# Nine buffers for raw W1, kept weight tiles, aligned columns and another order of the first loads in a gated shift-sum and FFN kernel

## The chip, the cores and the metric

The kernel runs on the 8 cores of one Trainium2 chip, each on its own slice of the tokens, with no exchange between them. The metric is the device time in microseconds of the slowest core. Each core has TensorE (PE, matmuls into the PSUM banks), VectorE (DVE), ScalarE (ACT), GpSimd (POOL) and SyncE (SP, which here only issues DMAs). Every engine works through its own instructions in order and waits on semaphores; a DMA that an engine issues waits in that engine's order too.

## The reference

Two sequences of 8192 tokens with 1024 features. The first layer is a gated sum of shifted values between layer norms, the second an FFN with a product of tokens added to its weights:

```python
x = x + LN(attn(LN(x)));  x = x + LN(ffn(LN(x)))
def attn(x):                                   # n = 9: no shift, and 8 shifts
    v = x @ value_W.T                          # 1024 x 1024
    gates = sigmoid(x @ gate_W.T)              # 9 x 1024 columns
    out = sum_k roll(v, -s_k) * gates[k]
    return LN(out) * gamma + beta
def ffn(x):                                    # H = 4096
    lt = x[:, 1:17]; even = lt[:, ::2]; odd = lt[:, 1::2]
    W1x = W1 + scale * outer(even[:4], odd[:4]); W2x = W2 + scale * outer(even[4:], odd[4:])
    return gelu(x @ W1x.T + b1) @ W2x.T + b2
```

## The kernel before

Each core owns 2048 tokens. It computes values and gates transposed (features on partitions, tokens along the row) for two halves of the tokens: half A, 1168 columns in y1A with the halo and the 16 tokens that the FFN's product needs, and half B, 1088 columns in y1B. For each half there are 8 blocks of 128 features (`dgi`), and for each block 10 groups: one of value weights and nine of gate weights. The group g (0 to 159) has one weight tile of 128 x 1024, cast to bf16 by a DMA that POOL issues (`load_w`, L582) into one of 11 buffers wb. A group is 8 steps (ko) of three matmuls in half A and two in half B (`group`, L784) into one of two G tensors of three PSUM banks; the evictions are ACT's (sigmoid into gb, a copy for the values), the products and sums DVE's (`unit`, L959 and L968). A unit U is a pair of gate groups.

The first block (groups 0 to 9) is done in three passes over parts of the columns (`first_group`, L766, with `early_group`, L752), since its tokens are still being normed: `load_x` (L314) on SP's queue brings 128 rows of x, DVE takes their statistics (`l1`, L903 to L907), POOL the mean and the reciprocal deviation (L559 to L570), ACT norms (`l1_norm`, L1186), PE transposes (`fill_l1`, L717) and ACT copies into y1A (`l1_evict`, L1199).

During half B other work is woven in by hand, at fixed groups: DVE norms earlier tiles (`step_a` to `step_e`), ACT sends them to y2T by a DMA transpose (`y2_turn`, L1276), and DVE adds the product term to the W1 weights in 32 blocks, two after every second unit from U = 50 (`w1_block`, L1026). The raw f32 block i comes by `load_w1` (L388), from SP's queue, into `HX[i % 3]`:

```python
if i >= 3:
    e.wait_ge(s_w1u, i - 2)
e.dma_start(HX[i % 3][:, :], w1_d.ap()[i, :, :]).then_inc(s_w1s[i % 3], 16)
```

In the same queue stand the loads of an_d and xo (`load_ca` L347, `load_cx` L359), which wait for y2T transposes, and the stores. Then the FFN runs in four blocks of 512 tokens: `hidden` (L836) and `output` (L864); W2's blocks are prepared during the first one (L1041). The second layer's norm of each output tile is `out_stats`, `out_norm` (L1396) and `out_add` (L1066), and `output` of tile i waits for `out_add(i - 2)`.

## Time and profile before

| | |
|---|---|
| median of 3 runs | 1065.4 us (1065.02 to 1068.04) |
| profiled execution | 1071.18 us |
| its span, slowest core (core 1) | 1069.6 us; the cores lie at 1055.1 to 1069.6 |
| PE busy | 1030.7 us, 96% |
| DVE busy | 642.6 us, 60% |
| ACT busy | 379.8 us, 36% |
| POOL busy | 269.9 us, 25% |
| moved by DMA | 150.19 MB |

The span goes from the first to the last instruction of a core. The profiled execution's own time is 1.6 us more than its span. A busy PE is not a PE at its peak, since matmuls are pipelined; the distance from start to start tells more than the duration of one.

### The profile page before, as it was taken

Reading aid. Unit: us, or ns where it says so; the run is one execution under the profiler, and the core shown is the slowest. Engines: PE = TensorE matmul, PEld = TensorE weight load, DVE = VectorE, ACT = ScalarE, POOL = GpSimd, SP = SyncE. Lnnn points to the kernel's source line nnn. Section 1 sums busy time; section 2 is a strip of 40 time slices with the busy share of each in tenths; the row PEclk is TensorE's granted clock in tenths of the full one; section 3 lists DMA queues with packets and bytes.
Section 4 is the critical chain, followed back from the end, with each engine's and each line's share of the span. In section 5 each row is a group of like instructions: output and inputs, shape, how many; then the busy total and the mean of one; then the engine's idle time right before and its main releaser. Section 6 shows DMA issues by size and latency. Waiting matters only on the chain.

```text
span 1069.6 us, 15659 instructions; the slowest of 8 cores (1055.1 to 1069.6 us)
## 1 busy us (share of the span) xinstructions
PE 1030.7 (96%) x5464; PEld 530.1 (50%) x5464; DVE 642.6 (60%) x700; ACT 379.8 (36%) x482; POOL 269.9 (25%) x437
## 2 busy tenths in 40 slices
PE   3999999999999999989898999999999999999997
PEld 2566666666664444444343444444444444444444
DVE  3747555755665899695969899665453454320033
ACT  4634444535443453332332344103420243023200
POOL 5333223312211454340523100321320122110010
PEclk9999999999999999999999999999999999999999
DMA  9698999986999789799695769455332234210012
GB/s 213 146 180 138 129 114 148 119 126 96 122 107 186 125 142 182 184 191 220 151 238 159 240 196 342 156 150 185 115 123 79 99 99 119 79 60 21 1 59 79
DMA packets 106765, 150.19 MB, mean 140 GB/s; under 512 B 48120, under 2 KB 64504, under 8 KB 106688
## 3 DMA queue, kind: packets, MB, share of 16 engines
q0 software_dynamic: 23040, 41.95, 29.1%
q1 hardware_dynamic: 41408, 96.74, 28.7%
q10 hardware_dynamic: 42240, 10.49, 8.3%
q8 instruction: 45, 0.74, 0.3%
q14 instruction: 32, 0.26, 0.1%
HBM read 155.36 MB, written 25.26 MB: 169 GB/s over the span
## 4 chain that ended last, share of the span: by engine, by line
PE 73%; DMA 10%; DVE 8%; issue 4%; POOL 3%; ACT 1%; SPq 0%; DVEq 0%; ACTq 0%; POOLq 0%
PE G L784 30%; PE Hp L836 20%; PE Op L864 20%; DMA y2T<-Sb 6%; DMA HX<-w 3%; DVE gb L959 2%; DVE acc L968 1%; PE G L766 1%; DMA xs<-xin 1%; POOL chs L559 1%; POOL chs L570 1%; DVE w1t L1026 1%; DVE bnb L903 1%; POOL chs L563 1%; DVE bnb L904 1%
## 5 line engine op out<-in xcount | busy, mean ns | idle before, releaser
L784 PE MATMUL G<-y1B,wb 128*128 128x512 bf16 x1280 | 280.1, 380 | 9.9 <-ACT gb L1331 7.1
L784 PE MATMUL G<-y1A,wb 128*128 128x347 bf16 (+1 forms) x1680 | 253.7, 313 | 0.0
L836 PE MATMUL Hp<-y2T,w1t 128*128 128x512 bf16 x1024 | 222.5, 379 | 0.0
L864 PE MATMUL Op<-w2t,h 128*128 128x512 bf16 x992 | 214.8, 379 | 0.0
L784 PEld LDWEIGHTS G<-y1A,wb 128*128 128x128 bf16 x1680 | 163.5, 97 | 90.0
L784 PEld LDWEIGHTS G<-y1B,wb 128*128 128x128 bf16 x1280 | 125.1, 98 | 161.2 <-issue 14.7
L959 DVE TENSOR_TENSOR gb<-gb,v 128x2048 f32<-128x2048 f32 x60 | 137.3, 2288 | 85.3 <-ACT gb L1328 73.1
L836 PEld LDWEIGHTS Hp<-y2T,w1t 128*128 128x128 bf16 x1024 | 100.0, 98 | 120.9 <-issue 1.3
L968 DVE TENSOR_TENSOR acc<-acc,gb 128x1024 f32<-128x1024 f32 (+1 forms) x120 | 149.7, 1248 | 16.6 <-DVE gb L959 5.5
L864 PEld LDWEIGHTS Op<-w2t,h 128*128 128x128 bf16 x992 | 97.1, 98 | 117.0
L582 POOL DMA_DIRECT2D wb<-wg x160 | 88.0, 552 | 253.7 <-PE G L784 241.9
L1390 ACT ACTIVATE h<-Hp,b1c 128x512 bf16<-128x512 f32 x128 | 88.0, 687 | 145.2 <-PE Hp L836 145.2
L1331 ACT ACTIVATE gb<-G 128x1024 f32<-128x1024 f32 x72 | 73.6, 1025 | 158.3 <-PE G L784 116.8
L559 POOL TENSOR_SCALAR chs<-chs,cst 128x1 f32<-128x1 f32 (+1 forms) x51 | 43.3, 848 | 269.7 <-DVE chs L907 269.7
L1328 ACT ACTIVATE gb<-G 128x1041 f32<-128x1041 f32 x63 | 65.5, 1040 | 126.5 <-PE G L784 126.5
L1053 DVE TENSOR_TENSOR Op<-Op,S 128x512 f32<-128x512 f32 x30 | 20.9, 696 | 116.8 <-PE Op L864 116.8
L1396 ACT ACTIVATE Op<-Op,ots 128x1024 f32<-128x1024 f32 x15 | 17.7, 1177 | 116.0 <-POOL ots L610 116.0
L559 POOL TENSOR_SCALAR ots<-ots,cst 128x1 f32<-128x1 f32 x16 | 4.7, 296 | 201.2 <-DVE ots L1061 189.3
L1066 DVE TENSOR_TENSOR S<-S,Op 128x1024 f32<-128x1024 f32 x15 | 18.3, 1220 | 51.7 <-ACT Op L1396 47.2
L1263 ACT ACTIVATE Sb<-S,chs 128x1024 bf16<-128x1024 f32 x16 | 19.8, 1236 | 70.2 <-POOL chs L570 70.2
L1005 DVE SCALAR_TENSOR_TENSOR S<-S,chs,S 128x1024 f32<-128x1024 f32 (+1 forms) x17 | 21.8, 1282 | 38.0 <-DMA S<-xo 33.1
L563 POOL TENSOR_TENSOR chs<-chs,cst 128x1 f32<-128x1 f32 (+1 forms) x51 | 40.8, 799 | 7.6
(109 smaller groups left out, 653.4 us busy)
## 6 DMA issues: line engine op xcount, KB each, us to landing
wb<-wg POOLq DMA_DIRECT2D x160, 256.0 KB, 7.8
HX<-w SPq DMA_DIRECT2D x36, 512.0 KB, 8.3
xs<-xin SPq DMA_DIRECT2D x17, 512.0 KB, 7.2
an_d<-an SPq DMA_DIRECT2D x16, 512.0 KB, 5.9
S<-xo SPq DMA_DIRECT2D x16, 512.0 KB, 4.2
S<-an_d SPq DMA_DIRECT2D x16, 512.0 KB, 4.6
x_d<-S SPq DMA_DIRECT2D x16, 512.0 KB, 3.0
S<-x_d SPq DMA_DIRECT2D x16, 512.0 KB, 3.2
```

The lines of the kernel that those rows point to most:

```text
L559: e.tensor_scalar(st[0:n, c + 3:c + 4], st[0:n, c + 1:c + 2], cst[0:n, 0:1], None, ADD).then_inc(s_pl, 1)
L563: return e.tensor_tensor(st[0:n, c + 2:c + 3], st[0:n, c + 3:c + 4], cst[0:n, 1:2], POW)
L582: e.dma_start(wb[g % NW][:, :], wg_d.ap()[g % 80, :, :]).then_inc(s_w[g % NW], 16)
L784: t = e.matmul(G[g % 2][:, b * 512:b * 512 + n], wb[g % NW][:, ko * 128:(ko + 1) * 128], src[:, ko * w + c:ko * w + c + n], start=(ko == 0 ...
L836: t = e.matmul(Hp[m % 3][:, :], w1t[:, ko * H + mg * 128:ko * H + (mg + 1) * 128], y2T[b % 2][:, ko * 512:(ko + 1) * 512], start=(ko == 0) ...
L864: t = e.matmul(Op[i % 2][:, oh * 512:(oh + 1) * 512], h[:, ko * 512 + sub * 128:ko * 512 + (sub + 1) * 128], _ap(w2t, oh * 16384 + ko % 8 ...
L959: t = e.tensor_tensor(gp, gp, _ap(vv, 32 - s, [[WB, 128], [2 * s, 2], [1, 1024]]), MUL)
L968: e.tensor_tensor(a[:, 0:w], a[:, 0:w], gt[:, q * GW:q * GW + w], ADD).then_inc(s_add, 1)
L1005: e.scalar_tensor_tensor(cx[0:n, :], ca[0:n, :], st[0:n, 6:7], cx[0:n, :], MUL, ADD).then_inc(s_vd, 1)
L1328: e.activation(_ap(gb[U % 2], c, [[2 * GW, 128], [347, 3], [1, 347]]), _ap(p, 0, [[1536, 128], [512, 3], [1, 347]]), AF.Sigmoid).then_inc( ...
L1331: e.activation(gb[U % 2][:, c:c + 1024], p[:, 0:1024], AF.Sigmoid).then_inc(s_gev, 1)
L1390: e.activation(h[:, mg * 512:(mg + 1) * 512], Hp[m % 3][:, :], AF.Gelu, bias=b1c[:, mg:mg + 1]).then_inc(s_gel, 1)
```

## The change

- `W1BUF` has nine buffers for raw W1 blocks, the three HX and six R in space that half A's kept weights leave; `W1_SEQ` gives the buffer of each block, `w1_due` the place of its load in SP's queue. Four loads are issued at group 71 and five at group 91. The prepared W1 is laid out block by block.
- The weight tiles of groups 0 to 9 have buffers of their own (wk), and groups 80 to 89, which need the same tiles, load nothing.
- The chunks of half A's groups are 352, 352, 336 columns (384, 384, 400 for the values) instead of 347 (390, 390, 388); an eviction takes two instructions.
- SP's queue loads x0 to x2, and POOL's the weights and x3 to x7 in one sequence that starts when x0 has landed. The first four tiles are normed, transposed and copied in halves, ACT touches its table before, the norms and transposes of tiles 4 to 9 stand at other places, and the first block's groups use six banks in turn.
- The stores of an_d for tiles of half B write whole rows, and their loads read pieces of 512 bytes instead.
- `out_add(0)` stands before `step_a(8)`.

```diff
-GW = 1041
+GW = 1056
...
-L1_AT = [(0, 0), (0, 2), (0, 4), (1, 0), (1, 2), (1, 4)]
+L1_AT = [(0, 4), (0, 6), (0, 7), (1, 2), (1, 3), (1, 4)]
+TP_AT = [(0, 5), (0, 7), (0, 8), (1, 4), (1, 5), (1, 6)]
...
+W1_SEQ = [0, 1, 2, 8, 3, 4, 5, 6, 7, 0, 1, 2, 8, 3, 4, 5, 6, 7, 0, 1, 2, 8, 5, 6, 7, 0, 1, 2, 8, 0, 1, 2]
+def w1_prev(i):
+    return [k for k in range(i) if W1_SEQ[k] == W1_SEQ[i]][-1]
+def w1_due(n):
+    return [i for i in range(9, 32) if max(w1_prev(k) for k in range(9, i + 1)) // 2 == n]
...
+def ring(g):
+    return g - 10 if g < 80 else g - 20
+def slot(g):
+    return (ring(g) + 9) % NW
...
+        wk = [at(f"wk{i}", 40960 + 2048 * i, [128, D], BF16) for i in range(10)]
+        R = [at(f"R{i}", 40960 + 4096 * i, [128, D], F32) for i in range(6)]
...
+        W1BUF = [HX[0], HX[1], HX[2]] + R
...
-                e.dma_start(_ap(an_d, (dgi // 8) * 1024 * D + (dgi % 8) * 128,
-                                [[D, 128], [128 * D, 8], [1, 128]]),
-                            _ap(an[dgi % 2], 0, [[D, 128], [128, 8], [1, 128]])
-                            ).then_inc(s_st[dgi % 2], 16)
+                if dgi < 8:
+                    e.dma_start(_ap(an_d, dgi * 128, [[D, 128], [128 * D, 8], [1, 128]]),
+                                _ap(an[dgi % 2], 0, [[D, 128], [128, 8], [1, 128]])
+                                ).then_inc(s_st[dgi % 2], 16)
+                else:
+                    e.dma_start(_ap(an_d, dgi * 128 * D, [[D, 128], [1, D]]),
+                                an[dgi % 2][:, :]).then_inc(s_st[dgi % 2], 16)
...
-                e.dma_start(S[ca_of(j)][:, :], an_d.ap()[i * 128:(i + 1) * 128, :]).then_inc(s_ca[i % 2], 16)
+                if i < 8:
+                    e.dma_start(S[ca_of(j)][:, :],
+                                an_d.ap()[i * 128:(i + 1) * 128, :]).then_inc(s_ca[i % 2], 16)
+                else:
+                    e.dma_start(_ap(S[ca_of(j)], 0, [[D, 128], [128, 8], [1, 128]]),
+                                _ap(an_d, 8 * 128 * D + (i - 8) * 128, [[D, 128], [128 * D, 8], [1, 128]])
+                                ).then_inc(s_ca[i % 2], 16)
...
             def load_w1(i):
-                if i >= 3:
-                    e.wait_ge(s_w1u, i - 2)
-                e.dma_start(HX[i % 3][:, :], w1_d.ap()[i, :, :]).then_inc(s_w1s[i % 3], 16)
+                if 4 <= i < 9:
+                    e.wait_ge(s_gmm, 102 + 2 * (i - 4))
+                elif i >= 9:
+                    e.wait_ge(s_w1u, w1_prev(i) + 1)
+                b = W1_SEQ[i]
+                e.dma_start(W1BUF[b][:, :], w1_d.ap()[i, :, :]).then_inc(s_w1s[b], 16)
...
-            for i in range(4):
-                load_x(i)
+            for i in range(3):
+                load_x(e, i)
+            for i in range(8, 14):
+                load_x(e, i)
             e.dma_start(b1c[:, :], b1_d.ap()[:, :]).then_inc(s_b1, 16)
             e.dma_start(cst[:, 4:5], _ap(scl_d, 0, [[0, 128], [1, 1]])).then_inc(s_scl, 16)
-            for i in range(4, 14):
-                load_x(i)
...
+                if g == 71:
+                    for i in range(4):
+                        load_w1(i)
                 if g == 85:
                     load_cx(0)
-                    for i in range(3):
+                if g == 91:
+                    for i in range(4, 9):
                         load_w1(i)
...
                 for n, U in enumerate(W1_U):
-                    if g == ug(U) + 2 and U < 75:
-                        load_w1(2 * n + 3)
-                        load_w1(2 * n + 4)
+                    if g == ug(U) + 2 and U <= 75:
+                        for i in w1_due(n):
+                            load_w1(i)
...
             def load_w(g):
-                if g >= NW:
-                    e.wait_ge(s_gmm, g - NW + 21)
-                e.dma_start(wb[g % NW][:, :], wg_d.ap()[g % 80, :, :]).then_inc(s_w[g % NW], 16)
+                if g < 10:
+                    e.dma_start(wk[g][:, :], wg_d.ap()[g, :, :]).then_inc(s_wk[g], 16)
+                    return
+                if 90 <= g <= 100:
+                    e.wait_ge(s_gmm, g + 5)
+                elif g > 10:
+                    e.wait_ge(s_gmm, g + 10)
+                e.dma_start(wb[slot(g)][:, :], wg_d.ap()[g % 80, :, :]).then_inc(s_w[slot(g)], 16)
...
-            load_w(0)
...
+            e.wait_ge(s_x[0], 16)
+            load_w(0)
+            load_x(e, 3)
+            l1(0)
             load_w(1)
-            l1(0)
+            l1(1)
+            l1(2)
             load_w(2)
-            l1(1)
             load_w(3)
-            l1(2)
+            l1(3)
+            load_x(e, 4)
             load_w(4)
             load_w(5)
-            l1(3)
-            for g in range(6, 10):
+            load_x(e, 5)
+            load_w(6)
+            load_x(e, 6)
+            for g in range(7, 10):
                 load_w(g)
+            load_x(e, 7)
             for i in range(4, 10):
                 l1(i)
             for p in range(NG):
-                if p + 10 < NG:
+                if p + 10 < 80 or 100 < p + 10 < NG:
                     load_w(p + 10)
+                if 90 <= p + 15 <= 100:
+                    load_w(p + 15)
...
+            def early_l1(i):
+                half = Tb if i % 2 == 0 else Xb
+                for hb in range(2):
+                    e.wait_ge(s_l1n if hb else s_nh, i + 1)
+                    if i >= 2:
+                        e.wait_ge(s_te if hb else s_eh, i - 1)
+                    for q in range(4):
+                        c = (hb * 4 + q) * 128
+                        t = e.transpose(half[hb][:, q * 128:(q + 1) * 128], xnb[i % 2][:, c:c + 128], id_b[:, :])
+                    t.then_inc(s_tf if hb else s_th, 1)
...
                 for ko in range(KO):
-                    t = e.matmul(G[kk][:, a - c0:b - c0], wb[kk][:, ko * 128:(ko + 1) * 128],
+                    if halves and ko == 4:
+                        e.wait_ge(s_te, F["l1", 2] + 1)
+                    t = e.matmul(G[kk][:, a - c0:b - c0], wk[kk][:, ko * 128:(ko + 1) * 128],
                                  y1A[:, ko * WA + a:ko * WA + b], start=(ko == 0), stop=(ko == KO - 1))
...
-                if n >= 2:
-                    e.wait_ge(s_gev, n - 1)
+                if n >= 6:
+                    e.wait_ge(s_gev, n - 5)
+                c = n // 2 % 3 * 512
                 for ko in range(KO):
-                    t = e.matmul(G[n % 2][:, 0:b - a], wb[kk][:, ko * 128:(ko + 1) * 128],
+                    t = e.matmul(G[n % 2][:, c:c + b - a], wk[kk][:, ko * 128:(ko + 1) * 128],
                                  y1A[:, ko * WA + a:ko * WA + b], start=(ko == 0), stop=(ko == KO - 1))
                 t.then_inc(s_gmm, 1)
...
                 if kk == 0:
-                    chunks = [(0, 390), (390, 390), (780, 388)] if half == 0 else \
+                    chunks = [(0, 384), (384, 384), (768, 400)] if half == 0 else \
                         [(64, 512), (576, 512)]
                 elif half == 0:
-                    chunks = [(32, 347), (379, 347), (726, 347)]
+                    chunks = [(32, 352), (384, 352), (736, 336)]
                 else:
                     chunks = [(32, 512), (544, 512)]
-                e.wait_ge(s_w[g % NW], 16 * (g // NW + 1))
+                kept = 80 <= g < 90
+                wt = wk[kk] if kept else wb[slot(g)]
+                if not kept:
+                    e.wait_ge(s_w[slot(g)], 16 * (ring(g) // NW + 1))
                 e.wait_ge(s_gev, g + 19)
                 for ko in range(KO):
                     for b, (c, n) in enumerate(chunks):
-                        t = e.matmul(G[g % 2][:, b * 512:b * 512 + n], wb[g % NW][:, ko * 128:(ko + 1) * 128],
+                        t = e.matmul(G[g % 2][:, b * 512:b * 512 + n], wt[:, ko * 128:(ko + 1) * 128],
                                      src[:, ko * w + c:ko * w + c + n], start=(ko == 0), stop=(ko == KO - 1))
                 t.then_inc(s_gmm, 1)
...
             for i in range(3):
-                fill_l1(i)
-            e.wait_ge(s_te, F["l1", 2] + 1)
-            e.wait_ge(s_w[0], 16)
-            early_group(0, 0, 384)
-            fill_l1(3)
-            e.wait_ge(s_w[1], 16)
+                early_l1(i)
+            e.wait_ge(s_eh, 3)
+            e.wait_ge(s_wk[0], 16)
+            early_group(0, 0, 384, True)
+            early_l1(3)
+            e.wait_ge(s_wk[1], 16)
...
-                    if ps < 2 and kk in (2, 4, 6):
-                        fill_l1(4 + 3 * ps + (kk - 2) // 2)
+                    if (ps, kk) in TP_AT:
+                        fill_l1(TP_AT.index((ps, kk)) + 4)
...
+                if i >= 20:
+                    e.wait_ge(s_w1u, i - 1)
+                b = W1_SEQ[i]
+                e.wait_ge(s_w1s[b], 16 * W1_SEQ[:i + 1].count(b))
...
-                e.scalar_tensor_tensor(w1t[:, ko * H + j * D:ko * H + (j + 1) * D], row[:, :],
-                                       oddT[:, c:c + 1], HX[i % 3][:, :], MUL, ADD).then_inc(s_w1u, 1)
+                e.scalar_tensor_tensor(w1t[:, i * D:(i + 1) * D], row[:, :],
+                                       oddT[:, c:c + 1], W1BUF[b][:, :], MUL, ADD).then_inc(s_w1u, 1)
...
-            for i in range(6):
+            for i in range(5):
                 l1(i)
             for ps in range(3):
                 for u in range(5):
                     first_unit(ps, u)
-                    for i in range(6, 10):
-                        if (ps, u) == ((0, 0), (0, 1), (0, 2), (1, 0))[i - 6]:
+                    for i in range(5, 10):
+                        if (ps, u) == ((0, 1), (0, 2), (0, 4), (0, 4), (1, 0))[i - 5]:
                             l1(i)
...
             out_stats(0)
+            out_add(0)
             step_a(8)
             step_b(8)
-            out_add(0)
...
+            def early_norm(i):
+                st = l1s[i]
+                e.wait_ge(s_l1r, i + 1)
+                if i >= 2:
+                    e.wait_ge(s_tf, F["l1", i - 2] + 1)
+                for hb in range(2):
+                    c = slice(hb * 512, (hb + 1) * 512)
+                    e.activation(xnb[i % 2][:, c], xs[i][:, c], AF.Identity, bias=st[:, 4:5],
+                                 scale=st[:, 2:3]).then_inc(s_l1n if hb else s_nh, 1)
+            def early_evict(i):
+                half = Tb if i % 2 == 0 else Xb
+                for hb in range(2):
+                    e.wait_ge(s_tf if hb else s_th, i + 1)
+                    dst = _ap(y1A, hb * 4 * WA + i * 128, [[KO * WA, 128], [WA, 4], [1, 128]])
+                    e.copy(dst, _ap(half[hb], 0, [[1024, 128], [128, 4], [1, 128]])).then_inc(s_te if hb else s_eh, 1)
...
-                p = G[n % 2]
+                p = G[n % 2][:, n // 2 % 3 * 512:(n // 2 % 3 + 1) * 512]
...
-                    e.activation(_ap(gb[U % 2], c, [[2 * GW, 128], [347, 3], [1, 347]]),
-                                 _ap(p, 0, [[1536, 128], [512, 3], [1, 347]]), AF.Sigmoid).then_inc(s_gev, 1)
+                    e.activation(_ap(gb[U % 2], c, [[2 * GW, 128], [352, 2], [1, 352]]),
+                                 _ap(p, 0, [[1536, 128], [512, 2], [1, 352]]), AF.Sigmoid)
+                    e.activation(gb[U % 2][:, c + 704:c + 1040], p[:, 1024:1360], AF.Sigmoid).then_inc(s_gev, 1)
...
-            l1_norm(1)
-            l1_evict(0)
-            l1_norm(2)
-            l1_evict(1)
-            l1_evict(2)
-            l1_norm(3)
-            l1_evict(3)
+            e.wait_ge(s_const, 1)
+            e.activation(cst[:, 5:6], cst[:, 0:1], AF.Identity).then_inc(s_act, 1)
+            for i in range(4):
+                early_norm(i)
+                early_evict(i)
             for ps in range(3):
                 for kk in range(10):
                     first_evict(ps, kk)
-                    if ps < 2 and kk in (2, 4, 6):
-                        l1_evict(4 + 3 * ps + (kk - 2) // 2)
+                    if (ps, kk) in TP_AT:
+                        l1_evict(TP_AT.index((ps, kk)) + 4)
```

POOL's queue at the start of the program, before. wb are weight tiles, xs tiles of x, l1s their statistics, cst and id constants; the number behind a name's underscore only tells tensors apart.

```order
L582 DMA wb0_57<-wg 128x1024
L613 MEMSET cst_111 128x1
L614 MEMSET cst_111 128x1
L615 MEMSET cst_111 128x1
L616 MEMSET id_f_103 128x128
L618 AFFINE_SELECT id_f_103<-id_f_103 128x128
L622 CAST id_b_104<-id_f_103 128x128
L582 DMA wb1_58<-wg 128x1024
L559 TENSOR_SCALAR l1s0_117<-l1s0_117,cst_111 128x1
L563 TENSOR_TENSOR l1s0_117<-l1s0_117,cst_111 128x1
L570 TENSOR_SCALAR l1s0_117<-l1s0_117,cst_111 128x1
L582 DMA wb2_59<-wg 128x1024
```

The same place after the change; wk are the kept weight tiles.

```order
L673 MEMSET cst_127 128x1
L674 MEMSET cst_127 128x1
L675 MEMSET cst_127 128x1
L676 MEMSET id_f_119 128x128
L678 AFFINE_SELECT id_f_119<-id_f_119 128x128
L682 CAST id_b_120<-id_f_119 128x128
L637 DMA wk0_51<-wg 128x1024
L353 DMA xs3_48<-xin 128x1024
L615 TENSOR_SCALAR l1s0_133<-l1s0_133,cst_127 128x1
L619 TENSOR_TENSOR l1s0_133<-l1s0_133,cst_127 128x1
L626 TENSOR_SCALAR l1s0_133<-l1s0_133,cst_127 128x1
L637 DMA wk1_52<-wg 128x1024
```

The first weight load moved behind the constants and behind x0, and x3 stands in this queue.

ACT's queue at the start, before: the norm of a tile (L1186) and its copy from the transposes in PSUM (Tb, L1199).

```order
L1186 ACTIVATE xnb0_49<-xs0_45,l1s0_117 128x1024
L1186 ACTIVATE xnb1_50<-xs1_46,l1s1_118 128x1024
L1199 COPY y1A_44<-Tb0 128x8x128
L1186 ACTIVATE xnb0_49<-xs2_47,l1s2_119 128x1024
L1199 COPY y1A_44<-Tb1 128x8x128
```

After:

```order
L1447 ACTIVATE cst_127<-cst_127 128x1
L1290 ACTIVATE xnb0_49<-xs0_45,l1s0_133 128x512 x2
L1298 COPY y1A_44<-Tb0 128x4x128
L1298 COPY y1A_44<-Tb1 128x4x128
L1290 ACTIVATE xnb1_50<-xs1_46,l1s1_134 128x512 x2
L1298 COPY y1A_44<-Xb0 128x4x128
L1298 COPY y1A_44<-Xb1 128x4x128
L1290 ACTIVATE xnb0_49<-xs2_47,l1s2_135 128x512 x2
```

A tile's copies now stand ahead of the next tile's norm, and one instruction on a constant stands ahead of all.

SP's queue around group 105, before: the load of an_d into S1 waits for a transpose into y2T, and loads of W1 stand behind it.

```order
L363 DMA x1_d<-S2_95 128x1024
L321 DMA an_d<-an1_88 128x8x128
L347 DMA S1_94<-an_d 128x1024
L359 DMA S2_95<-xo 128x1024
L388 DMA HX2_80<-w1 128x1024
L388 DMA HX0_78<-w1 128x1024
```

After:

```order
L415 DMA x1_d<-S2_111 128x1024
L369 DMA an_d<-an1_104 128x1024
L394 DMA S1_110<-an_d 128x1024
L411 DMA S2_111<-xo 128x1024
L443 DMA HX2_96<-w1 128x1024
L443 DMA R5_66<-w1 128x1024
```

The queue's order is the same; before, the W1 loads there are those of blocks 5 and 6, after, those of blocks 11 and 12.

## Rows read from the trace of the kernel before

**Rows 1.** Spans of the cores.

```profile
core 1: 1069.6 us, clock 0.996
...
core 5: 1055.1 us, clock 0.997
```

**Rows 2.** Waits of PE on core 1: us in total, times, longest.

```profile
PE G L784 <- ACT gb L1331: 7.1, 4, 4.0
PE T L727 <- DVE acc L968: 2.9, 2, 1.8
```

**Rows 3.** PE's timeline on core 1: start us, us, instructions, idle before.

```profile
316.48 17.43 PE L784 MATMUL G<-y1B,wb 128*128 128x512 bf16 x80
...
614.79 1.89 PE L836 MATMUL Hp<-y2T,w1t 128*128 128x512 bf16 x8
...
674.57 55.42 PE L864 MATMUL Op<-w2t,h 128*128 128x512 bf16 x256
```

**Rows 4.** PE's timeline on core 5.

```profile
315.56 17.43 PE L784 MATMUL G<-y1B,wb 128*128 128x512 bf16 x80
...
599.89 1.89 PE L836 MATMUL Hp<-y2T,w1t 128*128 128x512 bf16 x8
...
658.86 27.79 PE L864 MATMUL Op<-w2t,h 128*128 128x512 bf16 x128
687.66 27.79 PE L864 MATMUL Op<-w2t,h 128*128 128x512 bf16 x128 [1.01 <-DVE S L1066]
715.28 55.42 PE L836 MATMUL Hp<-y2T,w1t 128*128 128x512 bf16 x256
770.54 55.42 PE L864 MATMUL Op<-w2t,h 128*128 128x512 bf16 x256
```

**Rows 5.** Waits of DVE on core 1, 316 to 615 us.

```profile
DVE w1t L1026 <- DMA HX<-w: 32.3, 4, 11.3
```

**Rows 6.** Waits of DVE on core 5, 316 to 615 us.

```profile
DVE w1t L1026 <- DMA HX<-w: 3.8, 2, 2.7
```

**Rows 7.** Timeline of SP's queue on core 1.

```profile
466.64 1.53 SPq L388 DMA_DIRECT2D HX<-w  x2
489.24 0.33 SPq L347 DMA_DIRECT2D S<-an_d  x1
...
490.14 0.86 SPq L388 DMA_DIRECT2D HX<-w  x2
```

**Rows 8.** DVE's timeline on core 1.

```profile
502.82 1.29 DVE L1026 SCALAR_TENSOR_TENSOR w1t<-HX,oddT,HX 128x1024 bf16<-128x1024 f32 x1 [11.33 <-DMA HX<-w]
```

**Rows 9.** PE's timeline on core 1, half A.

```profile
62.99 253.65 PE L784 MATMUL G<-y1A,wb 128*128 128x390 bf16 x1680
...
104.39 30.29 PE L784 MATMUL G<-y1A,wb 128*128 128x347 bf16 x202
```

**Rows 10.** PE's timeline on core 1, first pass.

```profile
27.84 3.19 PE L766 MATMUL G<-y1A,wb 128*128 128x448 bf16 x16
30.87 0.61 PE L717 MATMUL Tb<-id_b,xnb 128*128 128x128 bf16 x8
```

**Rows 11.** Timeline of the start on core 1, three engines.

```profile
9.74 1.28 ACT L1186 ACT_TABLE_LOAD   x1 [9.74 <-POOL l1s L570]
...
12.13 0.69 DVE L903 BATCH_NORM_STATS2 bnb<-xs 128x6 f32<-128x512 f32 x1 [2.08 <-DMA xs<-xin]
...
19.45 2.72 PE L752 MATMUL G<-y1A,wb 128*128 128x384 bf16 x8 [1.35 <-ACT y1A L1199]
```

**Rows 12.** Busy time by stretch: PE, PEld, DVE, ACT, POOL, PE clock, DMA share, GB/s.

```profile
28.00:36.00 8.00, 8.00 (x56) 4.59 (x54) 6.18 (x11) 7.04 (x10) 2.96 (x4) 1.00 0.97 198
```

**Rows 13.** DMA issues of the page: KB each, us to landing; then DVE on core 5.

```profile
an_d<-an SPq DMA_DIRECT2D x16, 512.0 KB, 5.9
...
S<-an_d SPq DMA_DIRECT2D x16, 512.0 KB, 4.6
...
789.98 1.22 DVE L1066 TENSOR_TENSOR S<-S,Op 128x1024 f32<-128x1024 f32 x1 [3.48 <-ACT Op L1396]
```

66 lines of the change are left out of this document (38 added, 28 removed).

## The prediction

> **What bounds the kernel now.** I read first the spans of the cores. The time is that of the slowest one, and the cores differ: core 1 takes 1069.6 us, core 5 takes 1055.1 [rows 1]. Both run the same program at the same granted clock, so 14 us of core 1 are waits that core 5 doesn't have. TensorE (PE) is busy for 96% of the span, so I asked for its waits: on core 1, the largest after the start are 7.1 us behind ACT's evictions of G and 2.9 behind DVE's sums [rows 2]. PE's own timeline places them. On core 1 the second half of the gate matmuls runs from 316.48 to 614.79, 298.3 us; on core 5 from 315.56 to 599.89, 284.3 us [rows 3, 4]. The first FFN block takes 59.8 us on core 1 (614.79 to 674.57), 59.0 on core 5 (599.89 to 658.86).
>
> The waits of DVE in that half give the cause: 32.3 us in 4 waits of the W1 block (L1026) for the DMA into HX on core 1, against 3.8 us in 2 on core 5 [rows 5, 6]. DVE is in order, so the sums of the gate units queue behind it, then ACT's evictions, then PE. SyncE's queue shows why the DMA is late: it issues two W1 loads at 466.64, then nothing until 489.24, because the next entry, S<-an_d, waits for a DMA transpose of y2T; the W1 loads behind it go out at 490.14, and DVE, idle for 11.33 us, gets its block at 502.82 [rows 7, 8]. With three HX buffers the loads are issued at most three blocks ahead.
>
> Two smaller costs lie elsewhere. The first half issues 1680 matmuls from 62.99 to 316.48 [rows 9, 3], and the start shows PE without a matmul of G until 19.45 [rows 11].
>
> **The change part by part.** All sums are against the profiled execution: 1071.2 us for a span of 1069.6 on core 1, so 1.6 us lie around the span. The median of the runs shown is 1065.4, 5.8 us less: what the slowest core waits for differs from run to run.
>
> *Nine buffers for raw W1.* The work on DVE is the same, 32 blocks. The order of SyncE still has the load of S from an_d ahead of the W1 loads, but those are now nine blocks ahead for the blocks 9 to 21 and seven for 22 to 28. A unit with two blocks comes every 4 groups of 3.45 us (16 matmuls of 215.8 ns; [rows 4]: 256 of the same width from 715.28 to 770.54), so nine blocks are some 62 us and seven 48. The stall of SyncE was 489.24 - 468 = 21 us, plus about 13 us to landing (490.14 to 502.82): 34 us, less than either. The last three blocks are four ahead, 28 us at best, with no transpose ahead of them that the order shows. So I take the wait as gone on every core. What is late next is ACT's gb, on which DVE waits anyway; core 5 shows the half in that case, 284.3 us. Core 1 gains 298.3 - 284.3 = 14.0 us, and 0.8 in the FFN's first block. Bounds: 0 if another wait takes over, 14.8 at most. I take 14.8. The ten kept weight tiles (no load for groups 80 to 89) and the stores of an_d in whole rows only thin the DMA traffic there; they go with this term, at 0 of their own.
>
> *Aligned columns.* A gate group was three chunks of 347 columns; 202 such matmuls fill 30.29 us, which less the last one's own 0.31 is 149.2 ns from start to start [rows 9]. The 448 wide matmuls of the first pass go 16 in 30.87 - 27.84 = 3.03 us, 189.4 ns [rows 10]: 448 columns at 2.4 GHz are 186.7, so 2.7 ns on top; for the 512 wide ones 215.8 - 213.3 = 2.5. For 347 the columns are 144.6, so 4.6 on top. All 1680 take 253.5 us, 150.9 each. The chunks that carry the 2.5 start at multiples of 32 columns; the new ones (0, 384, 768 and 32, 384, 736) do too. With 2.6 on top: 352, 352, 336 columns give 149.3 + 149.3 + 142.6 = 441.2 ns, x 504 = 222.4 us; 384, 384, 400 give 494.5 ns, x 56 = 27.7; together 250.1, a gain of 3.4 us. Bounds 0 and 3.6. I take 3.4: PE is without a gap there, so it all reaches the end. The eviction in two instructions instead of one costs ACT some 0.2 us x 63, beside a PE group of 3.5 us, nothing.
>
> The Trainium skill, "TensorE: Matmul & The Clock Gate", section "Back-to-back issue gap", gives the gap as N / 2.4 + 2.5 ns whatever the columns' start. By it the old chunks would already take 250.1 us, and the alignment would bring nothing.
>
> *The start.* x2 reaches DVE at 12.13, PE's first G matmul starts at 19.45 [rows 11]. ACT's table load (1.28 us at 9.74) is moved ahead of the first norm; w0 no longer shares the engines with x0 and x1, and is asked for only once x0 is there, so x2 should land 1 to 2 us earlier; halves let the first four matmuls start before the tile's second half is copied (0.6), but the in-order norm, copy, norm, copy of ACT now costs an estimated 2 x 0.7 + 2 x 0.6 = 2.6 us a tile, from 1.2 and 1.0 us for the whole instructions. From x0's landing at some 6.3 (9.74 is when its rstd is there, 3.4 later) three tiles end at 9.7 + 7.8 = 17.5, PE's first half about 17. That is 2.4 us. After it PE works through the first pass to 62.99, 43.5 us, of which by widths some 40.4 are matmuls and transposes (64 x 189.4 ns, 80 x 162.6, 80 narrow ones near 92, the early ones and 10 transposes) and 3.1 us waits, mostly of two banks for ACT. Six banks can take 2 of these. Against it stands the DMA: from 4 to 36 us the engines are busy without a gap (four rows of 8 us at 0.97 to 1.06, the last is shown in [rows 12]); the same tiles must come, so the tenth weight can't be there much before 35, and PE's first ten groups can't end much before 37. And the norms of tiles 5 to 8 are asked for by PE only one or two groups after DVE has them. I take 3.5 us for the whole start. Bounds: -1.5 (PE waits at the moved transposes) and +6 (2.4 and all 3.1).
>
> *out_add(0) before step_a(8).* On core 5 PE waits 1.01 us at 687.66 for it [rows 4]; on core 1 not at all. 0 for core 1, 1.0 for core 5 (bounds 0 and 1.0); the load of tile 8 hides the moved 1.2 us.
>
> *The an_d loads of tiles 8 to 15* now read 512 byte pieces. 0, as they are made in the FFN part, which has slack; see the last rival.
>
> Sum for core 1: 1069.6 - 14.8 - 3.4 - 3.5 = 1047.9. For core 5: 1055.1 - 3.4 - 3.5 - 1.0 = 1047.2. The two ways agree, and the cores draw together. The slowest of eight will keep some DMA waits: 1 us on top, 1048.9, and 1.6 around the span gives 1050.5, 14.9 us (1.4%) less than the median of before.
>
> **The rivals.** (a) The wait moves. SyncE's queue stays in order, transposes still take 20 us, and DVE has other DMAs to wait for (step_a's an_d tile, W2's HX). For it: the 21 us stalls of the queue itself stay; against it: the HX wait alone is 32.3 us, more than twice what PE loses [rows 5]. If half of core 1's 14.8 us return under another name: 1050.5 + 7.5 = 1058. (b) Columns alone set the matmul's time, as above: 1050.5 + 3.4 = 1053.9. For it: 2 ns of 149 is little; against: 1680 matmuls agree. (c) The start is bound by the DMA and gives nothing: 1054.0. For it: rows 12; against: PE's first matmul isn't among those that need the last tiles. (d) Slower: the strided an_d loads. Stores of that shape took 5.9 us against 4.6 for the plain load [rows 13]. In FFN blocks 1 and 2 four tiles each go load, DVE chain, transpose. On core 5 an output's addition ends at 791.2 [rows 13] where PE needs it 128 matmuls after 770.54, at 798.2 [rows 4], 7 us of slack, and I take it that a load may be some 1.8 us later than now before DVE feels it, as the xo load ahead of it lands about that late. Four loads later by L cost PE 4 (L - 1.8) - 7 us a block; it eats the whole gain of 15 us when L is above 5.5 us, twice the plain load. At L = 6: 1050.5 + 2 x 9.8 = 1070. Nothing near 5.5 is in the rows.
>
> **How the numbers follow.** Forecast 0.58 (own range 1046 to 1053.5), (a) 0.17, (b) 0.10, (c) 0.10, (d) 0.05. A measurement of this kernel can't tell 0.3%, 3.2 us, from no change. Faster by that means below 1062.2: the forecast, (b), (c) and all but 0.03 of (a), 0.92. Within: 0.03 of (a), which is 0.03. Slower: (d), 0.05. The range 1046 to 1059 takes in (a) to (c) and leaves out (d), the far part of (a), and 0.08 below, where the start gives its full 6 us.
>
> **What would show it.** Right: the waits of DVE for R and HX under 5 us on all cores, the second half of the gates 284 to 286 us on the slowest, the first half 250.1 between its first and last start, its first matmul at 59 to 60 us, no PE wait in the FFN's first output, spans within 4 us of each other. Wrong: L784's successor at 150.9 ns a matmul (b); the first half starting at 62 or later (c); a PE wait for DVE in the second half under another DMA (a); DVE waiting for S<-an_d in FFN blocks 1 and 2 (d).

## The result and the profile after

The changed kernel takes 1064.48 us (median of 20 runs) against 1069.35 for the kernel before (20 runs beside it): a ratio of 0.9952, 95% interval 0.9932 to 0.9972. It is faster by 0.5%, where I forecast 1050.5 us (range 1046 to 1059). The direction is right, the size isn't: the time lies 14.0 us above the forecast. Against the kernel before the change won 4.9 us, where the forecast was 14.9 under that kernel's 1065.4, the median of the three runs then at hand. The medians here and in the tables are over all runs, and the ratios leave out those runs in which the cores of a die were slowed.

The profiled execution took 1063.16 us. The spans of its cores (us, mean granted clock):

```profile
core 1: 1061.6 us, clock 0.995
core 2: 1051.3 us, clock 0.999
...
core 6: 1058.1 us, clock 0.996
```

Core 1 was 1069.6 before [rows 1]. The cores still lie 10 us apart. The two longest have the lowest granted clocks, 0.995 and 0.996. PE's timeline on core 1 (start us, us, instructions, idle before and what ended it), to set beside [rows 3]:

```profile
66.75 3.45 PE L872 MATMUL G<-y1A,wb 128*128 128x384 bf16 x20 [0.40 <-ACT gb L1411]
...
85.69 13.39 PE L872 MATMUL G<-y1A,wb 128*128 128x352 bf16 x90
100.01 217.85 PE L872 MATMUL G<-y1A,wb 128*128 128x352 bf16 x1464 [0.93 <-ACT gb L1441]
317.69 2.54 PE L872 MATMUL G<-y1B,wk 128*128 128x512 bf16 x11
...
602.29 1.89 PE L924 MATMUL Hp<-y2T,w1t 128*128 128x512 bf16 x8
...
661.25 41.60 PE L952 MATMUL Op<-w2t,h 128*128 128x512 bf16 x192
706.12 16.87 PE L952 MATMUL Op<-w2t,h 128*128 128x512 bf16 x64 [3.26 <-DVE S L1160]
```

The half B of the gates runs from 317.69 to 602.29, 284.6 us; it was 298.3. FFN block 1 takes 58.96 us. The other seven cores show 284.4 to 284.6 and 59.0 as well: PE's stall for W1 is gone everywhere. DVE's waits between 316 and 615 us on core 1 say the same (us in total, times, longest). No DMA stands among them, where HX stood with 32.3 us [rows 5]; DVE now waits for ACT, which waits for PE:

```profile
DVE gb L1050 <- ACT gb L1443: 28.6, 18, 5.5
DVE acc L1059 <- DVE gb L1050: 5.9, 32, 0.5
```

SP's queue still stalls behind the load of an_d, but the buffers now hide it. On core 1 it issues nothing between 463.59 and 480.19 us, and the products that it brings blocks of W1 for go on without a wait:

```profile
463.59 0.33 SPq L443 DMA_DIRECT2D HX<-w  x1
480.19 0.33 SPq L394 DMA_DIRECT2D S<-an_d  x1
...
488.63 2.47 DVE L1120 SCALAR_TENSOR_TENSOR w1t<-HX,oddT,R 128x1024 bf16<-128x1024 f32 x2
```

No run takes the nine buffers, the kept weight tiles and the row-wise stores of an_d apart. The 13.7 us of half B are theirs together, and these rows show the buffers' part in it.

The half A takes 66.75 to 317.69, 250.9 us, of which 0.93 is the wait at 100 us. So its matmuls take the 250 us of the forecast (253.5 before, [rows 9]).

What is wrong stands in the first and the last line. The half A starts at 66.75, before at 62.99; on the eight cores at 63.9 to 68.4, before at 62.1 to 63.3. Core by core that is 1 to 6 us later, and 3.2 in the mean (66.1 for 62.9). And near 702 us PE waits 3.26 us for DVE's `out_add(1)`, behind which the clock is low. Busy time and granted clock by stretch on core 1 (PE busy, PE clock, DMA share, GB/s):

```profile
700.00:705.00 5.00, 2.86 (x14) 1.00 0.29 55
705.00:710.00 5.00, 3.88 (x10) 0.52 0.97 311
710.00:715.00 5.00, 5.00 (x20) 0.80 0.64 189
715.00:720.00 5.00, 5.00 (x25) 1.00 0.48 87
```

At 0.52 of full speed nearly all of that stretch ran at the lower of the two levels, 1.2 GHz, and a part of the next. From the first output on core 1 takes 6.4 us longer than a core without the wait (393.1 against 386.7), half of it the wait itself, half the clock after it. That makes it the slowest.

In the first pass, PE's waits on core 1 for normed tiles and for weights are these, from 24 to 67 us:

```profile
PE Tb L788 <- ACT xnb L1280: 5.2, 5, 2.1
PE G L851 <- DMA wk<-wg: 1.2, 1, 1.2
```

In the kernel before, from 24 to 63 us, one wait for a normed tile stood there and none for weights:

```profile
PE Tb L717 <- ACT xnb L1186: 0.7, 1, 0.7
```

Over the eight cores PE waits 2.4 to 6.1 us for `xnb` (before 0.5 to 0.7) and 0.3 to 4.2 us for weights (before not at all). DVE and POOL show two of the causes. The first two lines are POOL's: w2 and w3 are issued at 13.40, behind the statistics of tile 2, x4 at 17.20, behind those of tile 3. Then DVE waits 9.29 us for x4, which it gets at 24.62 (20.7 before), and takes the statistics of tile 7 only at 45.45 (33.33 before), behind the products of a unit; the norm of tile 7 is what PE waits 2.14 us for at 50.76, on every core:

```profile
13.40 1.16 POOL L637 DMA_DIRECT2D wk<-wg  x2
...
17.20 0.62 POOL L353 DMA_DIRECT2D xs<-xin  x1 [0.15 <-issue]
...
24.62 0.69 DVE L991 BATCH_NORM_STATS2 bnb<-xs 128x6 f32<-128x512 f32 x1 [9.29 <-DMA xs<-xin]
...
44.18 1.36 DVE L1027 TENSOR_TENSOR acc<-acc,gb 128x448 f32<-128x448 f32 x2 [0.17 <-DVE gb L1019]
45.45 0.69 DVE L991 BATCH_NORM_STATS2 bnb<-xs 128x6 f32<-128x512 f32 x1
...
50.76 0.61 PE L788 MATMUL Tb<-id_b,xnb 128*128 128x128 bf16 x8 [2.14 <-ACT xnb L1280]
```

### The profile page after: what moved, and what is told of

It reads as the page before. It is cut to its first block, busy times and chain, and to the rows that moved or that the text cites. A ratio compares the mean times of both kernels' runs of the same rounds, so it can differ in the third digit from the quotient of the medians.

```text
span 1061.6 us, 15722 instructions; the slowest of 8 cores (1051.3 to 1061.6 us)
## 1 busy us (share of the span) xinstructions
PE 1028.5 (97%) x5464; PEld 531.3 (50%) x5464; DVE 643.8 (61%) x700; ACT 385.7 (36%) x554; POOL 254.2 (24%) x432
## 4 chain that ended last, share of the span: by engine, by line
PE 83%; DVE 6%; issue 3%; DMA 3%; ACT 2%; POOL 1%; ACTq 1%; DVEq 0%; POOLq 0%; SPq 0%
PE G L872 48%; PE Op L952 17%; PE Hp L924 16%; DMA an<-w 2%; DVE w2t L1135 1%; DVE bnb L991 1%; PE G L851 1%; DVE bnb L992 1%; PE T L809 1%; DVE gb L1019 1%; PE G L836 0%; DMA xs<-xin 0%; ACT xnb L1280 0%; POOL chs L615 0%; DVE acc L1027 0%
## 5 line engine op out<-in xcount | busy, mean ns | idle before, releaser
L872 PE MATMUL G<-y1A,wb 128*128 128x352 bf16 (+1 forms) x1680 | 250.2, 312 | 1.3 <-ACT gb L1441 0.9
L872 PE MATMUL G<-y1B,wb 128*128 128x512 bf16 x1120 | 243.4, 379 | 0.5 <-ACT gb L1443 0.5
L952 PE MATMUL Op<-w2t,h 128*128 128x512 bf16 x992 | 217.8, 382 | 3.3 <-DVE S L1160 3.3
L872 PEld LDWEIGHTS G<-y1B,wb 128*128 128x128 bf16 x1120 | 109.4, 98 | 131.1 <-issue 0.9
L643 POOL DMA_DIRECT2D wb<-wg x140 | 76.7, 549 | 281.3 <-PE G L872 271.9
L615 POOL TENSOR_SCALAR chs<-chs,cst 128x1 f32<-128x1 f32 (+1 forms) x51 | 37.0, 725 | 243.2 <-DVE chs L995 243.2
L1439 ACT ACTIVATE gb<-G 128x704 f32<-128x704 f32 x63 | 47.8, 758 | 121.4 <-PE G L872 114.5
L1374 ACT ACTIVATE Sb<-S,chs 128x1024 bf16<-128x1024 f32 x16 | 19.8, 1235 | 61.5 <-POOL chs L626 61.5
L619 POOL TENSOR_TENSOR chs<-chs,cst 128x1 f32<-128x1 f32 (+1 forms) x51 | 38.1, 747 | 7.6
```

The costliest lines, as they stand in the source:

```text
L615: e.tensor_scalar(st[0:n, c + 3:c + 4], st[0:n, c + 1:c + 2], cst[0:n, 0:1], None, ADD).then_inc(s_pl, 1)
L619: return e.tensor_tensor(st[0:n, c + 2:c + 3], st[0:n, c + 3:c + 4], cst[0:n, 1:2], POW)
L643: e.dma_start(wb[slot(g)][:, :], wg_d.ap()[g % 80, :, :]).then_inc(s_w[slot(g)], 16)
L872: t = e.matmul(G[g % 2][:, b * 512:b * 512 + n], wt[:, ko * 128:(ko + 1) * 128], src[:, ko * w + c:ko * w + c + n], start=(ko == 0), stop= ...
L952: t = e.matmul(Op[i % 2][:, oh * 512:(oh + 1) * 512], h[:, ko * 512 + sub * 128:ko * 512 + (sub + 1) * 128], _ap(w2t, oh * 16384 + ko % 8 ...
L1439: e.activation(_ap(gb[U % 2], c, [[2 * GW, 128], [352, 2], [1, 352]]), _ap(p, 0, [[1536, 128], [512, 2], [1, 352]]), AF.Sigmoid)
```

## The experiments

The kernel before took 1068.7, 1073.2, 1077.6 and 1079.3 us (medians) beside the four groups of experiments, and 1069.35 beside the changed kernel, while near kernels of different groups stayed close together. So inside a group I compare medians, and across groups the stages in the traces; a ratio of one group beside that of another carries the distance of the two medians of before. The tables give, over the eight cores of the profiled run: the start of half A, its length, and the time from the first output to the last (386.7 where nothing waits).

### The start, its parts and out_add

`old_start`: all of the start put back.

```diff
-            for i in range(4):
-                early_norm(i)
-                early_evict(i)
+            l1_norm(0)
+            l1_norm(1)
+            l1_evict(0)
...
-L1_AT = [(0, 4), (0, 6), (0, 7), (1, 2), (1, 3), (1, 4)]
+L1_AT = [(0, 0), (0, 2), (0, 4), (1, 0), (1, 2), (1, 4)]
...
-            for i in range(8, 14):
-                load_x(e, i)
+            for i in range(4, 14):
+                load_x(e, i)
```

> The changed kernel with the whole start put back as it was before (order and queues of the first loads, first norms and copies in whole tiles, two banks, old places of the transposes and norms of tiles 4 to 9). Kept weights, nine W1 buffers, aligned columns, out_add(0) and the an_d loads stay. In the profile of the changed kernel the first half of the gates starts at 63.9 to 68.4 us (mean 66.1), before at 62.1 to 63.4. Theory (the new start itself costs the 3.3 us): the half starts at 62 to 63.5 on all cores here, and the time is about 3 us under the changed kernel's, 0.992 of before. Rival (the kept weight tiles or their own semaphores cost it, not the start): the half still starts at 64 to 68, the time stays at 0.995.

`old_loads`: only the queues and the order of the first loads put back (SP's `load_x(0)` to `load_x(13)`, POOL's `load_w(0)` ahead of the constants).

> The changed kernel with only the order and the queues of the first loads put back: x0 to x13 all through SyncE's queue, the ten weights through GpSimd's, the first of them ahead of the constants. Halves, six banks and the new places stay. Theory A (the loads are late since GpSimd issues x4 to x7 and the weights behind the statistics that it computes; x7 landed at 39.8 us instead of 29.1, DMA engines idle between 15 and 22): x4 lands near 20.6 and x7 near 29 again, PE's waits for xnb and weights shrink, the half starts at 62 to 64, the time is 2 to 4 us under the changed kernel. Theory B (the moved places cost it): the wait for tile 7's norm, 2.1 us on each core, and most of the others stay, the half starts at 65 to 67, the time is as the changed kernel's.

`old_pos`: only the places of tiles 4 to 9 put back (L1_AT, TP_AT, and DVE's `l1`).

> The changed kernel with only the places put back: the transposes of tiles 4 to 9 on PE, their norms and copies on ACT and their statistics on DVE stand where they stood before; loads, halves and banks stay new. Theory A (late loads): tiles 4 to 7 land as late as in the changed kernel (24.5, 28.5, 32.2, 39.8 us) but are now asked for earlier, so PE and DVE wait longer: the half starts at 67 to 71 us, the time is 1 to 4 us over the changed kernel. Theory B (places): the half starts at 62 to 64, the time is 2 to 4 us under the changed kernel.

`early_issue`: POOL's loads ahead of the statistics, and DVE's statistics of tile 7 one unit earlier.

```diff
             load_w(0)
             load_x(e, 3)
+            load_w(1)
             l1(0)
-            load_w(1)
-            l1(1)
-            l1(2)
             load_w(2)
             load_w(3)
-            l1(3)
+            l1(1)
             load_x(e, 4)
             load_w(4)
+            l1(2)
             load_w(5)
             load_x(e, 5)
+            l1(3)
...
-                        if (ps, u) == ((0, 1), (0, 2), (0, 4), (0, 4), (1, 0))[i - 5]:
+                        if (ps, u) == ((0, 1), (0, 2), (0, 3), (0, 4), (1, 0))[i - 5]:
```

> The changed kernel with GpSimd's loads issued as soon as their buffer is free instead of behind the statistics: w1 ahead of l1(0), w2 and w3 ahead of l1(1), x4 and w4 ahead of l1(2), w5 and x5 ahead of l1(3); and DVE's statistics of tile 7 one unit earlier. Theory A (late loads): w2 lands at 15 to 16 us instead of 18.3, x4 at 19 to 20 instead of 24.5, x7 at 35 or earlier, first ten groups end near 39, the half starts at 59.5 to 62, the time is 4 to 6 us under the changed kernel, 0.990 of before. Theory B (places): only the 2.1 us wait of tile 7 goes, the half starts at 63 to 66, the time is 0 to 2 us under it.

| kernel | median us, ratio (interval) | half A starts | its length | outputs to end |
|---|---|---|---|---|
| changed | 1064.48, 0.9952 (0.9932 to 0.9972) | 63.9 to 68.4 | 249.8 to 252.6 | 386.7 to 393.1 |
| old_start | 1058.05, 0.9904 (0.9867 to 0.9940) | 61.9 to 64.1 | 249.8 to 250.1 | 386.8 to 393.6 |
| old_loads | 1062.96, 0.9945 (0.9915 to 0.9976) | 66.1 to 67.1 | 249.8 to 256.7 | 386.7 to 390.9 |
| old_pos | 1066.94, 0.9992 (0.9961 to 1.0023) | 69.5 to 73.1 | 249.8 to 255.8 | 386.7 to 391.1 |
| early_issue | 1061.98, 0.9928 (0.9896 to 0.9959) | 64.3 to 65.1 | 249.8 to 257.0 | 386.7 to 388.7 |

The start costs what the theory said and more: the medians with and without it are 6.4 us apart, and the ratios (0.9952 and 0.9904) put it at 5. The traces place 3.2 us of it at the start of half A (66.1 and 62.9 in the mean) and up to 2.8 in its length; where the rest lies isn't found. Neither of my two theories holds alone. With the loads back, x4 and x7 come in time and PE waits at most 0.2 us for weights, yet it waits 5.7 to 6.6 us for `xnb`, and the half starts at 66 to 67 (theory B). With the places back, it starts at 70 to 73 (theory A): the late loads are then asked for earlier. In early_issue x4 reaches DVE at 20.06 us on core 1 and PE's waits for weights are gone on all cores, but it waits 4.9 us for `xnb`. The start falls by 1.3 us in the mean (66.1 to 64.8), by the loads and the place of tile 7 together; the 5 us that the loads should give don't come. And a cost that I hadn't seen stands in the length: near 98 us PE waits for ACT, up to 5.0 us, on some cores of all kernels with a new start, not in old_start.

### Halves, banks and the second wait

`halves_only` and `banks_only` are old_start with one part of the new start each; `ca6_first` and `old_start_out` touch the outputs.

> The kernel with the start put back (old_start, 1058.05 us, 0.9904 of before), and of the new start only the halves: first four tiles normed, transposed and copied in halves, in the order norm, copy, norm, copy on ACT, with the table load ahead. In all kernels that have both halves and six banks ACT's first two DMA transposes near 87 us take 2.7 to 3.9 us to issue instead of 1.3 to 1.4, and PE waits up to 5.1 us near 98 us on most cores; in the kernel before and in old_start they don't. Theory (the in-order norm, copy of ACT costs in the first tiles, and the waits near 98 us come with the halves): the first half of the gates starts at 63 to 65 us, transposes issue in 2.7 us or more, the half takes 251 to 256, the time is 2 to 5 us over old_start. Rival (they come from the banks or from the moved places): the half starts at 61 to 63 and takes 249.9, the time is 0 to 2 us under old_start.

> old_start with, of the new start, only the six banks of the first pass. Theory (banks remove PE's waits for ACT's evictions in the first 30 groups, as I forecast, up to 2 us): the half starts at 60.5 to 61.5 instead of 61.9 to 64.1, and takes 249.9; the time is 1 to 2 us under old_start. Rival (the first pass waits for weights and norms, and the banks only move the waits): it starts at 62 to 64, same time within 0.1%. Third (the banks let PE and so the loads behind it run ahead, which brings the long issues of the DMA transposes near 87 us): transposes issue in 2.7 us or more, the half takes 251 to 256, 2 to 4 us slower than old_start.

```diff
             load_ca(5)
+            load_ca(6)
             load_xr(0)
             e.wait_ge(s_rb, 4)
...
-            load_ca(6)
```

> old_start with one line moved: SyncE issues the load of S from an_d for tile 7 (load_ca(6)) ahead of the loads of x_d and b2, not behind them. In old_start PE waits up to 4.2 us near 697 us for DVE's out_add(1) on six of eight cores, and the clock is then at half for some us, so 388 to 394 us remain from the first output on instead of 386.8. On core 6 DVE waits 2.3 us for that load (issued 655.7, landed 665.0). Theory (that wait comes through DVE's queue from the late load): DVE's wait at 665 goes, PE's waits at 697 fall to 0 to 2 us, the rest is 386.7 to 389 on all cores, the median falls by 3 to 4 us, to 0.987 of before. Rival (DVE's own work and its idle 3.5 us ahead of each out_add are what is late, or another load takes the wait): waits at 697 stay at 2 to 4 us, the time as old_start.

> old_start with out_add(0) put back behind step_b(8): the kernel before with only the W1 buffers, the kept weights, the aligned columns and the row-wise an_d. Theory (moving out_add(0) forward lays DVE idle for 3.5 us ahead of it, so that out_add(1) is late: the wait moved from 687 to 697 us): the waits near 697 go on most cores, and waits of 1 to 5 us for out_add(0) near 683 come instead; the rest from the first output on is about the same, 388 to 394, time within 2 us of old_start. Rival A (the move was a pure loss): time 3 us or more under old_start. Rival B (the move was a gain, as I forecast for core 5): 1 to 3 us over old_start.

| kernel | median us, ratio (interval) | half A starts | its length | outputs to end |
|---|---|---|---|---|
| halves_only | 1058.71, 0.9859 (0.9808 to 0.9910) | 61.0 to 61.9 | 250.1 to 252.7 | 386.7 to 392.5 |
| banks_only | 1056.18, 0.9840 (0.9796 to 0.9885) | 60.6 to 62.7 | 249.8 to 250.1 | 387.3 to 393.1 |
| ca6_first | 1057.73, 0.9851 (0.9800 to 0.9902) | 62.0 to 63.1 | 249.8 to 250.1 | 386.7 to 391.2 |
| old_start_out | 1061.59, 0.9899 (0.9845 to 0.9952) | 61.1 to 62.9 | 249.8 to 250.1 | 388.7 to 398.8 |

The banks are good for 1 us of start (62.9 to 61.9 in the mean) and the time is 1.9 us under old_start, as the theory said, though the mean start lies 0.4 us above its range. The halves bring the first matmul 1 to 1.5 us forward and half A too, to 61.4 in the mean, as the rival said. But with them, and without banks or moved places, come the waits for ACT, here at 93 to 96 us and up to 2.7 us. The half takes up to 252.7, as the theory said, and the median is 0.7 us above old_start's. ca6_first takes away DVE's wait, but PE's waits near 697 us stay at up to 2.9 us on six cores: the rival, DVE's own work is what is late, is right in the main. With out_add(0) put back, the wait is at 683 and longer, on core 0:

```profile
655.45 27.79 PE L945 MATMUL Op<-w2t,h 128*128 128x512 bf16 x128
692.31 30.60 PE L945 MATMUL Op<-w2t,h 128*128 128x512 bf16 x128 [9.07 <-DVE S L1153]
```

because `step_a(8)` ahead of it waits 4.04 us for its load:

```profile
685.78 0.69 DVE L984 BATCH_NORM_STATS2 bnb<-S 128x6 f32<-128x512 f32 x1 [4.04 <-DMA S<-an_d]
```

So moving `out_add(0)` is a gain (rival B of that run): 1061.59 us with it put back, beside 1057.73 for ca6_first in the same group and 1058.05 for old_start in another; the ratios, whose intervals are 0.5% to either side, can't tell them apart. The rests can, 398.8 us on the slowest core for 393.6. And the wait that is left moves from `out_add(0)` to `out_add(1)`, at most 4.0 us.

### The table line, the best kernel, and a failed repair

`halves_notab` is halves_only without ACT's table load, `tab_only` is old_start with it alone. `banks_ca6` joins banks_only and ca6_first. `banks_shadow` is banks_ca6 with:

```diff
             step_c(8)
+            out_stats(1)
             step_d(7)
             step_e(7)
-            out_stats(1)
             out_add(1)
```

> old_start with the six banks (banks_only, 1056.18 us, 0.9840 of before in its call) and with the load of tile 7's an_d ahead of those of x_d and b2 (ca6_first). Theory (the two are independent): the first half of the gates starts at 60.6 to 62.7 us, PE waits near 697 us are 0 to 3.1 us, the median is 1055 to 1056.5, the fastest kernel so far. Rival (the waits at 697 follow DVE's own work, and an earlier PE only asks earlier): waits of 2 to 4 us on most cores, 1056 to 1058.

> banks_ca6 with out_stats(1) ahead of step_d(7) and step_e(7) on DVE (and its partners on GpSimd and ACT alike), so that these two, 3 us, fill DVE's idle 3.5 us ahead of out_add(1). Theory (that idle time makes out_add(1) late): out_add(1) comes 3 us earlier, PE's wait near 697 goes on all cores; 2 to 3 us faster on the slowest core, 1052 to 1054. Rival (y2 of tiles 7 and 8 and their transposes come 3 us later; in ca6_first the last of them landed at 712.3, where PE without its wait would ask for it at 711.2): PE waits 1 to 4 us for y2T at the start of the second FFN block near 711 instead, the time is the same or up to 3 us over banks_ca6.

> halves_only without the line that loads ACT's table ahead of the first norm. In halves_only the first two DMA transposes on ACT's queue near 84 us took 2.1 to 3.4 us to issue, in old_start and banks_only 1.2 to 1.5. Theory (the halves, that is ACT's order and more instructions ahead, bring the long issues): they stay at 2.1 to 3.4, the first G matmul is 1.3 us later again, and the time is 0 to 1.5 us over halves_only's 1058.7. Rival (the table line brings them): issues of 1.2 to 1.5, no PE wait near 93 us, the half takes 249.8 to 250.1.

> old_start with, of the new start, only the line that loads ACT's table ahead of the first norm. Theory (the halves bring the long issues of the transposes, the table line is harmless and gains 1.3 us at the start): the first G matmul at 17 to 18.5 us instead of 18.2 to 19.8, transposes issue in 1.2 to 1.5 us, the first half of the gates starts at 61 to 62.5 and takes 249.8 to 250.1; 0 to 1 us under old_start. Rival (the table line brings them): issues of 2.1 us and more, PE waits near 93 to 98 us, 250.5 to 253 for the half, 0 to 2 us over old_start.

| kernel | median us, ratio (interval) | half A starts | its length | outputs to end |
|---|---|---|---|---|
| banks_ca6 | 1055.97, 0.9823 (0.9784 to 0.9862) | 61.5 to 62.4 | 249.8 to 250.1 | 386.9 to 391.5 |
| banks_shadow | 1060.17, 0.9866 (0.9821 to 0.9912) | 60.9 to 63.3 | 249.8 to 250.1 | 391.0 to 395.4 |
| halves_notab | 1056.95, 0.9834 (0.9790 to 0.9877) | 60.7 to 63.0 | 249.8 to 251.5 | 386.7 to 393.0 |
| tab_only | 1060.42, 0.9862 (0.9819 to 0.9906) | 61.2 to 63.3 | 250.3 to 251.3 | 387.0 to 395.1 |

banks_shadow fails as its rival said. The wait for `out_add(1)` is 0.8 us or less, and PE waits 2.6 to 5.7 us for the transpose of tile 8 instead. On core 5:

```profile
656.50 55.42 PE L945 MATMUL Op<-w2t,h 128*128 128x512 bf16 x256
716.98 13.32 PE L917 MATMUL Hp<-y2T,w1t 128*128 128x512 bf16 x50 [5.07 <-DMA y2T<-Sb]
```

Two chains through DVE are both close to their end there, and each place in its order serves one at the other's cost. banks_ca6 is as forecast. Its median is the lowest of all, but banks_only, 0.2 us above it, can't be told from it. halves_notab keeps the long issues (2.8 to 3.9 us), as its theory said; its time, which was to lie 0 to 1.5 us above halves_only, lies 1.8 under it, in another group.

tab_only fits neither side: the first two transposes issue in 1.24 to 1.35 us, the third takes 4.1 to 5.1, and PE waits 0.3 to 1.3 us near 94 to 96 us on all eight cores. One line of work ahead of all, and another transpose is the slow one. That pointed to the place of the code.

### ACT's code and the moved places

`after_pad` is the changed kernel, `banks_pad14` is banks_ca6, with a pad:

```diff
+            for _ in range(16):
+                e.wait_ge(s_const, 1)
```

(14 in the second). `hb_pad` is banks_ca6 with halves, table line and 16 of them. `old_loads_dve` is old_loads with DVE's order of `l1` put back.

> The changed kernel with 16 waits that are already fulfilled ahead of ACT's first norm: no other instruction differs. The trace shows a fetch of ACT's code (14 KB on an instruction queue) at 93.6 us in old_start, 91.1 with two instructions more (tab_only) and 84.1 with 14 more (halves_only); each time the DMA transposes that ACT issues around it take 2.1 to 5 us instead of 1.25, and PE waits for ACT near 93 to 98 us when three come late. By the number of instructions the fetch falls at about ACT's 193rd. Theory (the place of ACT's code against its fetches sets it): with 16 more the fetch comes at 70 to 80 us, ahead of the transposes, which then issue in 1.25 to 1.5 us; PE doesn't wait near 98 us, the first half takes 249.8 to 250.1 on all cores instead of up to 252.6; 0.5 to 2 us faster than the changed kernel (0.9952). Rival (the load of the DMA engines there sets it): the issues stay at 2 us and more, the half at 250 to 253.

> banks_ca6 (1055.97 us, 0.9823 of before in its call), whose transposes near 84 us issue in 1.25 to 1.5 us, with 14 fulfilled waits ahead of ACT's first norm, as many instructions as the halves add. Theory (place of the code): the fetch comes at 84 to 86 us, the first two transposes take 2 to 3.9 us to issue, PE waits 0.5 to 3 us near 93 us, the first half takes 250.1 to 253 us on most cores; 0.5 to 3 us slower than banks_ca6. Rival (the halves' own work brings it): nothing changes, 249.8 and 1056.

> Six banks, halves and table line, with the old loads and the old places of tiles 4 to 9, the load of tile 7's an_d first, and 16 fulfilled waits ahead of ACT's first norm. Theory (halves and banks are good, and only ACT's code fetch spoilt the halves): the first half of the gates starts at 59.5 to 61 us and takes 249.8 to 250.1; 1053.5 to 1055.5, 0 to 2 us under banks_ca6. Rival (the halves shift the wait elsewhere): start at 61 to 62 or a half of 251 and more, 1056 to 1058. By both, what old_loads (start at 66.1 to 67.1) has on top of this one is the price of the moved places of tiles 4 to 9 alone.

> old_loads (old loads; new halves, banks and places; the half starts at 66.1 to 67.1 us, PE waits 0.6, 2.0, 1.6 and 2.1 us for the norms of tiles 4 to 7) with the statistics of tiles 5 to 9 on DVE at their old places; transposes on PE and norms on ACT stay at the new ones. Theory (DVE's statistics stand behind the products of the first units, and PE waits for them through GpSimd and ACT): PE's waits for xnb fall under 2 us in sum, the half starts at 60.5 to 63; 3 to 5 us under old_loads' 1062.96. Rival (the new places on ACT and PE cost it): the half still starts at 65 or later, the time is as old_loads'.

| kernel | median us, ratio (interval) | half A starts | its length | outputs to end |
|---|---|---|---|---|
| after_pad | 1061.94, 0.9857 (0.9806 to 0.9908) | 65.2 to 71.2 | 249.8 to 250.1 | 386.7 to 388.1 |
| banks_pad14 | 1058.42, 0.9827 (0.9783 to 0.9872) | 60.9 to 63.4 | 249.9 to 252.7 | 386.7 to 391.3 |
| hb_pad | 1057.68, 0.9821 (0.9777 to 0.9865) | 61.5 to 62.3 | 249.8 to 250.1 | 386.7 to 393.4 |
| old_loads_dve | 1059.58, 0.9839 (0.9793 to 0.9886) | 61.4 to 62.8 | 250.6 to 251.8 | 386.8 to 394.1 |

The pads move the slow issues as forecast. In the changed kernel, on core 6, ACT's three transposes and PE's next start read:

```profile
89.71 3.05 ACTq L1331 DMA_TRANSPOSE tpu<-spu  x1
...
93.02 2.22 ACTq L1331 DMA_TRANSPOSE tpu<-spu  x1
...
95.32 5.50 ACTq L1302 DMA_TRANSPOSE y1B<-xnb  x1
100.98 0.76 ACT L1439 ACTIVATE gb<-G 128x704 f32<-128x704 f32 x1 [6.96 <-issue]
...
102.22 2.07 PE L872 MATMUL G<-y1A,wb 128*128 128x352 bf16 x13 [2.60 <-ACT gb L1441]
```

With 16 fulfilled waits more and nothing else changed, on the same core:

```profile
87.31 1.34 ACTq L1331 DMA_TRANSPOSE tpu<-spu  x1
...
90.70 1.25 ACTq L1331 DMA_TRANSPOSE tpu<-spu  x1
...
92.04 2.85 ACTq L1302 DMA_TRANSPOSE y1B<-xnb  x1
95.05 0.76 ACT L1439 ACTIVATE gb<-G 128x704 f32<-128x704 f32 x1 [3.34 <-issue]
```

and PE doesn't wait there on any core. The 14 waits bring the slow issues (first two 2.5 to 4.1 us) into a kernel that hadn't them, and PE waits 0.7 to 2.5 us on seven cores. The times of these two kernels can't be told apart (ratios 0.9827 and 0.9823); their stages can. The fetch itself is one row of the DMA's list (queue, packets, MB, share), which in banks_pad14 on core 4 stands in the stretch 84 to 88 us, where its first transpose is issued, at 84.67:

```profile
q14 instruction: 1, 0.01, 0.9%
```

and in banks_ca6 on the same core not there, but from 92 to 96, behind the third transpose:

```profile
q14 instruction: 1, 0.01, 0.6%
```

It is so on all eight cores. In banks_pad14 the fetch comes at 83.7 to 86.4 us and the first two transposes issue from 83.3 to 89.4; in banks_ca6 it comes at 92.5 to 96.6. On core 6, whose rows stand above, it moves from 90.2 in the changed kernel to 77.2 in after_pad. The 14 KB that the expectation gives for one fetch are 8: the page of the changed kernel counts 32 packets and 0.26 MB on that queue.

old_loads_dve settles the other cause. PE's waits for xnb on core 1 from 24 to 67 us, old_loads first, then with DVE's order put back:

```profile
PE Tb L781 <- ACT xnb L1273: 6.6, 5, 2.1
```

```profile
PE Tb L781 <- ACT xnb L1273: 2.2, 4, 1.1
```

The start falls from 66.1 to 67.1 to 61.4 to 62.8. In the mean that is 66.6 to 62.0, so of the moved places it is DVE's that cost 4.6 us. The new places on ACT and PE cost nothing against hb_pad (61.5 to 62.3). hb_pad itself starts no earlier than banks_ca6 and takes 1057.68 us: its rival, that the halves only shift the wait, is right.

after_pad starts half A up to 71.2, later than the changed kernel. There PE waits 5.2 us for weights (core 2), which come behind POOL's statistics; why more than without the pad isn't settled.

## Why the prediction was wrong, point by point

*Nine buffers for raw W1*: right. 298.3 became 284.6 on core 1 (I said 284.3), FFN block 1 fell from 59.8 to 59.0, and no DMA wait for W1 is left, though SP's queue still stands still for 16 us. No other wait took its place in half B, so rival (a) fell there. The 13.7 us belong to the buffers with the kept tiles and the row-wise stores.

*Aligned columns*: right, 250 us (249.8 to 250.1 where nothing else waits) for 253.5. So the alignment counts, and rival (b), by which nothing changes, fell. The Trainium skill, "TensorE: Matmul & The Clock Gate", section "Back-to-back issue gap", gives N / 2.4 + 2.5 ns. The new chunks agree with it (147.0 ns measured, 147.0 by the formula) and the old ones don't (149.2 measured, 147.1 by the formula). One step of this part is wrong: I put the split eviction and ACT's transposes at nothing since they lie beside PE. They do, except where ACT's queue holds three slow issues: 2.6 us on core 6 of the changed kernel, 5.0 on core 7 of old_loads.

*The start* is the step that failed, in sign. I took a gain of 3.5 us (bounds -1.5 to +6). The first G matmul did come earlier, at 17.87 for 19.45. But half A begins 1 to 6 us later than before, 3.2 in the mean, and with the old start in its place the kernel is 6.4 us faster by the medians, 5 by the ratios. By the medians, forecast gain and measured loss together are 9.9 of the 14 us. Three terms of it were mis-sized:
- I wrote that PE asks for the norms of tiles 5 to 8 one or two groups after DVE has them, and gave at most -1.5 for it. PE waits 5.2 us for them on core 1, as DVE's statistics had been put behind products that wait for ACT. Putting these back alone is worth 4.6 us of start (old_loads_dve).
- I held the DMA to be busy without a gap, so that the same tiles come at the same time. But the loads were put into POOL's order behind its statistics. On every core PE then waits for weights, 0.3 to 4.2 us; x4 comes 3.9 us later on core 1, 2.4 at most on the others. In the changed kernel that is small, 1.3 us with the place of tile 7 (early_issue), since the places mask it. With the old places it costs 8.8 us (70.8 for 62.0 in the mean, old_pos against hb_pad, which differ besides only in the pad and in the load of tile 7's an_d).
- On top of six banks the halves gain nothing: with them the first matmul starts 1 to 2 us earlier and half A at 61.5 to 62.3 (hb_pad), without them at 61.5 to 62.4 (banks_ca6). This is rival (c) for its own part. Alone, with two banks, they start half A 1.5 us earlier (halves_only, 61.4 for 62.9) and lose it again in its length. The six banks give 1 us, where I had up to 2.

*The slowest of eight, 1 us on top*: mis-sized. In old_start the fastest core takes 1049.9 us and the slowest 1056.5, and its median, 1058.05, is 4.1 above the 1054.0 that my sum gives with no gain at the start. These are the rest of the 14 us (6.4 + 3.5 + 4.1). They sit mostly in one place: in old_start the cores start half A within 61.9 to 64.1, while the time from the first output on spans 386.8 to 393.6.

*out_add(0) before step_a(8)*: the gain is real and larger than my 1.0 (398.8 us from the first output on the slowest core of old_start_out, 393.6 in old_start), but it moves the wait to `out_add(1)` (rival (a), in another stage). I said that PE would not wait in the FFN's first output; it waits 0.3 to 3.3 us on four cores. With W1's stall gone the cores come into this stage with no slack.

*The an_d loads*, rival (d): no wait of DVE for S<-an_d shows in the later blocks, and the rest after 720 us is the same as before. It fell.

What I should have read: the order of each engine shows DVE's `l1` moved behind `first_unit`, and the trace of before shows what a unit waits for there. I had the term and its sign, and no price from a row.

## What to carry to other kernels

A load that one engine issues in the order of its own arithmetic is late by that arithmetic; put it ahead of every wait that it doesn't need. When work is moved "to where it is asked for", price it on the engine it is moved on: what stands ahead of it waits for others too. Take the parts of a combined change one at a time: here W1's buffers, the columns and the banks, with the load of tile 7 moved and with the kept tiles, the row-wise stores and `out_add(0)` of the change (banks_ca6), give 1055.97 us, where the whole of the change gave 1064.48. The ratios, 0.9823 and 0.9952, overstate the distance, as the kernel before took 1077.6 us beside the one and 1069.35 beside the other.

## What the runs showed of the hardware

- The place of an engine's code matters. Without a fetch of code beside them, the first two DMA transposes on ACT's queue issue in 1.24 to 1.8 us (one took 2.7, in banks_ca6), and the third in 1.5 to 4.0. With an 8 KB fetch beside them, they take 1.6 to 4.3 us, and the third up to 7.2 (old_loads, core 7). 14 to 16 instructions that do nothing bring the fetch there or take it away, and PE then waits 0.3 to 5.0 us or not at all. That the fetch is ACT's own is drawn from its moving with ACT's count of instructions (on core 2 at 93.6 us in old_start, 91.1 with 2 more, 84.1 with 14 more, 72.9 with 30 more), not from a label. Why the issues are longer, by the fetch's traffic or by a stalled instruction stream, isn't shown.
- The price of a wait of PE near 697 us is not its length alone, and it isn't a fixed one either. On old_start's core 6 a wait of 3.7 us cost 6.6 us from the first output to the end, as the granted clock was 0.50 and 0.84 in the next two stretches of 5 us; on core 4, 2.4 cost 4.1, with 0.94 and 0.72. But on core 2 of old_start_out 1.8 cost 2.0, and on core 6 of ca6_first 2.9 cost 3.0, with a clock of 1.00 behind it.
- Columns' starts count: 90 gate matmuls of 352, 352 and 336 columns from 32, 384 and 736 fill 13.39 us, which less the last one's 0.31 is 147.0 ns each, 441 for three; three of 347 from 32, 379 and 726 took 448 [rows 9]. That is one column less, and 7 ns. The width can't be the cause: in the kernel before all three chunks are 347 wide, and on core 1 their gaps are 146 to 147 ns for the chunk from 32 and 150 to 151 for those from 379 and 726. The value chunks from 0, 390 and 780 take 164, 168 and 167.
